# Attention weights of a pair first in the vector engine's turn, with a second buffer and an input ring of ten

## What was changed

In the vector engine's turn, `attend` is called for both graphs of pair m before anything else; it ran in four pieces between the steps of the other pairs. The weights go to a buffer of two slots, alternating with the turn. TensorE transposes the adjacency of pair m+1 at the end of turn m; it transposed that of pair m near the start of turn m. The input ring has 10 slots where it had 11.

```diff
--- before.py
+++ after.py
@@ -54,7 +54,7 @@
 AHEAD = FULL - TAILS
 
 ORDER = tuple(range(AHEAD)) + tuple(b for i in range(TAILS) for b in (AHEAD + i, FULL + i))
-IN_RING = 11
+IN_RING = 10
 RING = 4
 OUT_RING = 8
 CAP = TOKENS + P
@@ -153,7 +153,7 @@
         xnT = sb("xnT", [P, TPP * P])
         h_sb = sb("h_sb", [P, 2, 2, TPG, HA])
         sig = sb("sig", [P, 2, TPG, NODES])
-        att = sb("att", [P, 2, TPG, NODES])
+        att = sb("att", [P, 2, 2, TPG, NODES])
         den = sb("den", [P, 4, 2, TPG])
         st2 = sb("st2", [P, TPP, 6])
         mv2 = sb("mv2", [P, TPP, 2])
@@ -664,17 +664,18 @@
                     last = v.bn_aggr(mv1[:, t, :], st1[:, t - lo, :])
                 last.then_inc(stats1, 1)
 
-            def attend(i, p, t):
-
-                if t == 0:
-                    dve.wait_ge(adjT_g, 2 * i + p + 1)
-                    dve.wait_ge(sig_g, 2 * i + p + 1)
-
-                last = v.scalar_tensor_tensor(
-                    out=att[:, p, t, :], in0=adjT_ps[:, p, t * NODES:(t + 1) * NODES],
-                    scalar=mask_t[:, bass.ds((2 * i + p) * TPG + t, 1)], in1=sig[:, p, t, :], op0=ALU.mult, op1=ALU.mult)
-                if t == TPG - 1:
-                    last.then_inc(att_g, 1)
+            def attend(i, p, slot):
+
+                dve.wait_ge(adjT_g, 2 * i + p + 1)
+                dve.wait_ge(sig_g, 2 * i + p + 1)
+                if begun(i, 2):
+
+                    dve.wait_ge(agg_g, 2 * (i - 2) + p + 1)
+                for t in range(TPG):
+                    last = v.scalar_tensor_tensor(
+                        out=att[:, slot, p, t, :], in0=adjT_ps[:, p, t * NODES:(t + 1) * NODES],
+                        scalar=mask_t[:, bass.ds((2 * i + p) * TPG + t, 1)], in1=sig[:, p, t, :], op0=ALU.mult, op1=ALU.mult)
+                last.then_inc(att_g, 1)
 
             def by_graph(cols, i):
                 return cols[:, bass.ds(i * TPP, TPP)].rearrange("p (g t) -> p g t", t=TPG)
@@ -701,7 +702,7 @@
             def residual_and_place(m, slot):
 
 
-                i, res, put, now = m - 1, valid(m - 1), valid(m - 3), valid(m)
+                i, res, put = m - 1, valid(m - 1), valid(m - 3)
                 if res:
                     dve.wait_ge(agg_g, 2 * i + 2)
                     n = step(v.tensor_tensor(den[:, 0, :, :], agg_v[:, :, :, D], by_graph(mask_t, i), ALU.mult))
@@ -711,8 +712,6 @@
                 if res:
                     dve.wait_ge(dve_step, n)
                     n = step(v.reciprocal(den[:, 2, :, :], den[:, 1, :, :]))
-                if now:
-                    attend(m, 0, 0)
                 if res:
                     dve.wait_ge(dve_step, n)
                     n = step(v.tensor_tensor(den[:, 3, :, :], den[:, 2, :, :], by_graph(mask_sq, i), ALU.mult))
@@ -728,29 +727,22 @@
                     ins.then_inc(xmid_done, 1)
                 if put:
                     r = pick(r)
-                if now:
-                    attend(m, 0, 1)
                 if put:
                     place(m - 3, slot, r)
 
-            def variance_and_attention(m):
-
-
-                i, var, now, n = m - 1, valid(m - 1), valid(m), None
+            def variance(m):
+
+                i, var, n = m - 1, valid(m - 1), None
                 if var:
                     dve.wait_ge(xmid_done, i + 1)
                     dve.sem_inc(dve_passed, 1)
                     for t in range(TPP):
                         n = step(v.bn_stats(st2[:, t, :], xmid[:, bass.ds(i * TPP + t, 1), :].rearrange("p a c -> p (a c)")))
-                if now:
-                    attend(m, 1, 0)
                 if var:
                     dve.wait_ge(dve_step, n)
                     dve.sem_inc(dve_passed, 1)
                     for t in range(TPP):
                         n = step(v.bn_aggr(mv2[:, t, :], st2[:, t, :]))
-                if now:
-                    attend(m, 1, 1)
                 if var:
                     dve.wait_ge(dve_step, n)
                     n = step(v.tensor_scalar(var_eps[:, :], mv2[:, :, 1], EPS, -0.5, ALU.add, ALU.mult))
@@ -846,8 +838,11 @@
                     shift2(r)
 
             def turn(m, slot):
+                if valid(m):
+                    attend(m, 0, slot)
+                    attend(m, 1, slot)
                 residual_and_place(m, 1 - slot)
-                norm_and_route(m, variance_and_attention(m))
+                norm_and_route(m, variance(m))
 
             stats_of(0)
             setup_weights()
@@ -1118,7 +1113,7 @@
                     pe.wait_ge(att_g, 2 * i + p + 1)
                     for it in range(TPG):
                         for jt in range(TPG):
-                            last = mm(agg_v[:, p, it, :], att[:, p, jt, it * P:(it + 1) * P], h_sb[:, slot, p, jt, 0:D + 1],
+                            last = mm(agg_v[:, p, it, :], att[:, slot, p, jt, it * P:(it + 1) * P], h_sb[:, slot, p, jt, 0:D + 1],
                                       start=(jt == 0), stop=(jt == TPG - 1))
                     last.then_inc(agg_g, 1)
 
@@ -1153,8 +1148,6 @@
             def turn(m, slot):
                 if valid(m + 1):
                     project(m + 1, 0)
-                if valid(m) and begun(m):
-                    transpose_adj(m)
                 if valid(m - 3):
                     rank(m - 3)
                 if valid(m - 2):
@@ -1168,6 +1161,8 @@
                     transpose_x(m + 2)
                 if valid(m):
                     aggregate(m, slot)
+                if valid(m + 1) and begun(m + 1):
+                    transpose_adj(m + 1)
 
             transpose_x(0)
             transpose_adj(0)
```

## The program it belongs to

```python
def _L0_gnn_ref(x, adj, mask, W, b, a1, a2, att_b):
    h = jnp.einsum('bni,di->bnd', x, W) + b
    s1 = h @ a1
    s2 = h @ a2
    logits = s1[:, :, None] + s2[:, None, :] + att_b
    att = jax.nn.sigmoid(logits) * adj
    att = att * mask[:, :, None] * mask[:, None, :]
    att = att / (jnp.sum(att, axis=-1, keepdims=True) + 1e-08)
    h_new = jnp.einsum('bij,bjd->bid', att, h)
    return h_new * mask[:, :, None]

def _L0_ffn_ref(x, gate_w, gate_b, w1, b1, w2, b2, gamma, beta):
    gate_logits = x @ gate_w + gate_b
    topk_vals, topk_idx = jax.lax.top_k(gate_logits, 2)
    topk_w = jax.nn.softmax(topk_vals, axis=-1)
    h = jax.nn.relu(jnp.einsum('bsh,ehf->bsef', x, w1) + b1)
    expert_out = jnp.einsum('bsef,efh->bseh', h, w2) + b2
    sel = jnp.take_along_axis(expert_out, topk_idx[:, :, :, None], axis=2)
    y = x + jnp.sum(topk_w[..., None] * sel, axis=2)
    return layernorm(y) * gamma + beta

x = x + _L0_gnn_ref(_layernorm(x), adj, nodemask, ...)
x = x + _L0_ffn_ref(_layernorm(x), ...)
```

## Baseline

| what | before |
|---|---|
| median of 3 runs | 481.98 us |
| the profiled execution | 479.75 us, span of its trace 477.9 us |
| busy: TensorE (PE) | 299.6 us, 63% |
| busy: vector engine (DVE) | 320.1 us, 67% |
| busy: scalar engine (ACT) | 233.2 us, 49% |
| busy: GpSimd (POOL) | 330.2 us, 69% |
| first scatter starts | 48.46 us |
| last scatter starts | 211.18 us |
| first send of the second stage starts | 228.89 us |
| last send starts | 409.5 us |

### One profiled run, no edit

How to read it: one execution, slowest core, us unless ns; L and a number is a source line. 1 busy time by engine, 2 the same in 40 slices (tenths; PEclk the granted TensorE clock), 3 DMA queues, 4 the chain that set the end, 5 groups by cost and what they waited for, 6 DMA issues and landing times.

```text
span 477.9 us, 11821 instructions
## 1 busy us (share of the span) xinstructions
PE 299.6 (63%) x2128; PEld 259.5 (54%) x2128; DVE 320.1 (67%) x1550; ACT 233.2 (49%) x607; POOL 330.2 (69%) x362
## 2 busy tenths in 40 slices
PE   2787975779876663105998988898888997000000
PEld 1666865669765562004877777777777886000000
DVE  3999888876989764501766667665555565089992
ACT  2768788877888433101333333333333444045662
POOL 6642777777777777650677777777777777537885
PEclk9998899987989765555999999999999999555555
DMA  7931455544456623786667777777777752197833
GB/s 203 280 104 64 145 157 182 193 163 156 159 162 209 211 101 111 208 247 189 191 181 224 219 220 200 221 221 209 238 221 224 222 177 72 44 327 207 265 122 113
DMA packets 78200, 87.93 MB, mean 184 GB/s; under 512 B 10343, under 2 KB 65581, under 8 KB 78020
## 3 DMA queue, kind: packets, MB, share of 16 engines
q1 hardware_dynamic: 43780, 44.87, 33.7%
q0 software_dynamic: 10720, 25.32, 14.8%
q10 hardware_dynamic: 23648, 17.19, 12.4%
HBM read 55.60 MB, written 32.72 MB: 185 GB/s over the span
## 4 chain that ended last, share of the span: by engine, by line
PE 24%; DVE 19%; issue 15%; ACTq 13%; ACT 10%; DMA 6%; POOL 6%; SPq 5%; DVEq 1%; POOLq 0%
PE psum L1216 9%; PE psum L1205 7%; ACT hid L561 4%; ACTq L270 4%; ACTq L556 4%; POOL sorted_x L399 4%; ACTq L271 3%; DMA sorted_x<-xrow,rows 3%; ACT z L584 3%; DVE st L661 2%; DVE rs L1019 2%; PE psum L1121 2%; PE psum L1139 2%; DVE xmid L725 2%; POOL token_y L421 1%
## 5 line engine op out<-in xcount | busy, mean ns | idle before, releaser
L421 POOL DMA_INDIRECT token_y<-yb,xb x143 | 142.2, 994 | 60.1 <-issue 33.9
L399 POOL DMA_INDIRECT sorted_x<-xrow,rows x128 | 123.2, 963 | 41.6 <-issue 38.9
L561 ACT ACTIVATE hid<-psum,b_sb 128x256 f32<-128x256 f32 (+1 forms) x188 | 69.4, 420 | 139.4 <-PE psum L1205 56.3
L1216 PE MATMUL psum<-w_sb,hid 128*128 x572 | 83.7, 283 | 10.7 <-ACT hid L561 10.4
L1216 PEld LDWEIGHTS psum<-w_sb,hid 128*128 128x128 f32 x572 | 74.9, 192 | 21.1 <-issue 18.3
L1205 PE MATMUL psum<-xbT,w_sb 128*128 128x256 f32 (+1 forms) x376 | 82.0, 341 | 2.0 <-DVE xbT L962 1.8
L971 DVE TENSOR_TENSOR yb<-psum,b_bc 128x256 f32<-128x256 f32 x94 | 33.8, 360 | 64.0 <-PE psum L1216 59.0
L1205 PEld LDWEIGHTS psum<-xbT,w_sb 128*128 128x128 f32 x376 | 57.9, 193 | 7.5 <-DVE xbT L962 4.1
L962 DVE COPY xbT<-psum 128x256 f32<-128x256 f32 x94 | 33.2, 353 | 22.9 <-PE psum L1195 22.9
L976 DVE SCALAR_TENSOR_TENSOR yb<-yb,xb 128x128 f32<-128x128 f32 x143 | 46.1, 351 | 3.3
L1195 PE MATMUL psum<-ident_aug,xb 128*128 128x128 f32 x143 | 33.0, 288 | 24.0 <-DMA xb<-sorted_x 20.6
(11 more groups left out here) (155 smaller groups left out, 530.7 us busy)
## 6 DMA issues: line engine op xcount, KB each, us to landing
xb<-sorted_x SPq DMA_DIRECT2D x49, 258.0 KB
w_sb<-w_dram ACTq DMA_DIRECT2D x83, 128.0 KB
adj_in<-adj_dram SPq DMA_DIRECT2D x32, 256.0 KB, 3.0
got<-token_y SPq DMA_DIRECT2D x16, 512.0 KB, 4.3
xb<-sorted_x SPq DMA_DIRECT2D x45, 129.0 KB
out_dram<-res ACTq DMA_DIRECT2D x16, 256.0 KB, 2.5
w_sb<-w_dram SPq DMA_DIRECT2D x27, 128.0 KB
xmid<-x_dram SPq DMA_DIRECT2D x6, 512.0 KB, 7.0
```

Source lines behind the costliest of these rows:

```text
L399: pool.indirect_dma_start(sorted_x, bass.IndirectOffsetOnAxis(ap=rows[:, slot, t, k:k + 1], axis=0), xrow[:, slot, k, t, :], None).then_in ...
L421: pool.indirect_dma_start(token_y, bass.IndirectOffsetOnAxis(ap=xb[:, q, t, TO:TO + 1].bitcast(I32), axis=0), yb[:, h, t, :], None, bounds ...
L561: last = act.activation(hid[:, u % RING, c, 0:n], psum[:, 2 + u % 2, c * BT:c * BT + n], ACT.Relu, bias=b1_sb[:, c, e])
L1216: last = mm(psum[:, 4 + u % 2, t * D:(t + 1) * D], hid[:, u % RING, c, t * P:(t + 1) * P], w2_sb[:, e, c * D:(c + 1) * D].rearrange("p a c ...
```

## Timing with the edit

Change in run time: +0.72%.

The changed kernel took 484.75 us, the median of 21 runs (481.41 to 487.57); the kernel before took 481.49 us in 21 runs beside it (478.65 to 483.33). The ratio is 1.0072, with a 95% interval of 1.0051 to 1.0093: 0.7% slower, about 3.3 us. The execution profiled after took 483.74 us, with a span of 482.0 us where it was 477.9 us.

A forecast was written before the change was run, and what follows sets the result against it. The prediction took GpSimd to bound the kernel in both stretches the change can reach. Delays of 0.8 and about 0.4 us made 1.2 us, the lost slot 0: 482.0 + 1.2 = 483.2 us, range 480.8 to 486.0.

The forecast's parts named there:

- the outcome called likeliest: Whole kernel: a time within 0.3% of the kernel before, chance 0.48, against faster 0.14 and slower 0.38.
- what counts in the routing stage is when GpSimd starts: Routing loop: scatters follow each other every 1.27 us, so only the first one's start counts, set by the vector engine.
- two more products ahead of the first placement cost 0.8 us: Vector engine before pair 0's placement: four products ahead instead of two, about 0.39 us net each, delay it 0.8 us.
- the waits that the products no longer fill: Vector engine's turns before the first scatter: unfilled waits between dependent small steps, 0.1 to 0.2 us a turn, about 0.4 us.
- that the earlier transposition only speeds up engines that wait anyway: Routing loop: earlier adjacency transposition and second buffer speed up engines that wait for GpSimd anyway; no term in the sum.
- that the second pair needs no gap: Second pair's first scatter: slack of 2.0 us (56.89 to 58.86) takes the same delay without a gap.
- the lost slot costs nothing: Input ring of ten: a load one unit later only eats GpSimd's backlog, 0 us; 1 to 3 us if loads land late.

## Looking back

### Why the prediction was right in direction and too small in size

The forecast was 483.2 us (480.8 to 486.0), 1.2 us slower; the measurement was 484.75 us, about 3.3 us slower. It lies in the range because the range was wide: the sum behind the forecast gave about a third of the slowdown, and the outcome called likeliest, within 0.3% of the kernel before, did not come.

**Main cause.** With the four attention products of a pair in front of everything else in its turn, the vector engine gives GpSimd its first row numbers later, and GpSimd's 128 scatters and 143 sends are what the kernel's time hangs on. With the four products woven in again, and the second buffer, the early transposition and the ring of 10 kept, the kernel took 481.26 us, 1.0011 of the kernel before (0.9987 to 1.0035), and the first scatter went from 51.78 back to 48.33 us. The clock doesn't explain this difference: over the timed runs the mean granted clock was 0.833 in both kernels.

**Right in the main: what counts in the routing stage is when GpSimd starts.** Its scatters go every 1.27 us, and 3.32 of the 4.31 us by which the last one came later were there at the first. The profiled executions followed the last scatter: from its start to the end of the trace all six took between 266.1 and 268.4 us. But late row numbers can also open gaps further on, 0.86 us in the changed kernel and 1.77 us with the products woven in up to turn 3 only.

**Right: two more products ahead of the first placement cost 0.8 us.** Turn 3 up to the placement grew by 0.98 us; two products at 0.39 us (1.57 for four) account for 0.78 of them.

**Wrong in size: the waits that the products no longer fill, put at 0.1 to 0.2 us a turn and 0.4 us in all.** Against the kernel with the products woven in again they cost 0.79 us in turn 1, 0.50 in turn 2 and the remaining 0.20 in turn 3: 1.49 us. The forecast took a product that moves within a turn as nearly neutral. It isn't: woven in, four products lengthen a turn by 0.78 to 1.04 us, in front by 1.54 to 1.57. A third to a half of their time had been free, because it lay in the gaps between steps that depend on each other. In turn 1 four such gaps, of 0.11 to 0.24 us, make 0.70 of the 0.79 us.

**Wrong: that the earlier transposition only speeds up engines that wait anyway.** The residual needs only the aggregation of the last pair, but the products need the adjacency of this one, which TensorE transposes behind that aggregation even in the changed kernel. So the first instruction of the vector engine's turn now waits for more. It began turn 1 at 26.14 us, where the kernel with the products woven in again began at 24.98: 1.16 us that the sum didn't have, 0.82 of them idle for the adjacency. About 0.38 us are the order's by the estimate from the two traces; the other 0.78 us came from TensorE, which in this execution was late from its first matmul on. With the transposition at its old place the wait at the head of turn 1 was 1.69 us instead of 0.82.

**Wrong in the profiled execution: that the second pair needs no gap.** Its first scatter waited 0.86 us more than the plain 0.30. The slack had been read too large: a scatter started 0.80 us after its row numbers at the earliest (62.24 to 63.04 us in the changed kernel), so of the 1.97 us before the change only 1.17 were slack. The time from the first pair's placement to the second's grew by 2.02 us (9.42 to 11.44 us), and 2.02 less 1.17 is the gap. The growth is the wait of 2.00 us for the adjacency at the head of turn 4, and that took place at a mean granted clock of 0.74. With the products woven in up to turn 3 only, turn 4 had them in front at full clock, did not wait for the adjacency, and the second pair had no gap.

**What the terms add up to.** The first four, 0.78, 1.49, 1.16 and 0.86 us, make 4.3 us, of the 4.46 us by which the last scatter differs between the traces of the two kernels (211.03 and 215.49). The medians of the changed kernel and the one before differ by 3.3 us. The terms are those of single executions, of kernels whose runs spread over 5 to 6 us; about 2.65 us (0.78, 1.49 and 0.38) do not hang on that execution's late TensorE or its clock in turn 4, and how much gaps like that of 0.86 us add in a typical run stays open.

**Right: the lost slot costs nothing.** The kernel before with a ring of 10 took 0.9992 of its time (0.9972 to 1.0011), though TensorE's wait for loaded units rose from 20.6 to 33.1 us. GpSimd's idle time between its sends stayed at 43.3 us, so its backlog took the later loads up.

**What a wait between two operations costs.** For the small operations here (128x4) one that waits for the operation just before it starts 0.21 us behind it, where one that waits for nothing recent starts 0.08 us behind; behind four operations on 128x128, what follows starts 1.28 us after the first of them with a wait and 1.04 us without. In "VectorE: DVE Perf Modes", section "The DRAIN you can't avoid", the Trainium skill reports eight copies that took 13.88 us with a semaphore behind each and 13.88 us with one behind the last only, so that the semaphore cost nothing extra there. The traces of this kernel differ, and for it they decide. If its waits were free too, the 0.70 us of gaps in turn 1 would not be there.

### What to carry to other kernels

Independent work woven into a chain of short dependent steps was partly free here: a third to a half of it. Before gathering it into one block, measure how much a turn shrinks without it, not how long it takes. An instruction put at the head of an in-order engine's turn makes everything behind it wait for its inputs, so look at what the new first instruction needs and when the other engine delivers it. Where one engine is saturated, what counts is when it starts and whether each batch is ready in time, and repairing the start does not by itself keep the later batches on time. A wait seen in one trace may be that execution's: before it is put down to a change, compare the other engine's clock and progress just ahead of it.

### What the runs showed of the hardware

- With the products woven in up to turn 3 only, the first scatter came 3.2 us sooner than in the changed kernel (48.57 against 51.78 us) and the last one only 2.5 us sooner (212.98 against 215.49): gaps of 1.77 us came up in later turns where the changed kernel had 0.86.
- TensorE's granted clock differed between executions of the same routing code. In the kernel before it was 1.00 between 12 and 24 us and 0.83 between 40 and 60 us; in the same kernel with a ring of 10 it was 0.86 and 1.00. The 16 matmuls of an aggregation took 1.95 us at full clock, 3.53 and 3.65 us in the two slow stretches read above (80 to 90 us with the products woven in up to turn 3 only, 40 to 60 us in the changed kernel). What TensorE waited for just ahead did not tell the two apart: before the fall in the kernel before it had waited 1.85 us for the scalar engine and 0.27 for the vector engine, in the kernel with a ring of 10, without a fall, 1.86 and 0.92. With the products in front in turn 3 it had waited 2.03 and 1.24 us ahead of the fall, with them woven in again, without one, 2.03 and 0.91. Why the clock fell in one and not in the other stays open.
- In all six traces GpSimd pauses for 2.05 to 2.09 us once, late in the scatters. It is after the 113th in each, at 191.43 us in the kernel before and at 195.72 in the changed one. No wait of the profile explains it, and it wasn't tested.
